# The order of SyncE's transfers in the first heads, and products without a reader on TensorE

## The edit

On SyncE, the store of mask 9 moves behind the loads of head 1's stack, and the store of mask 8 moves behind the stack of head 2. The stores of masks 13 and 14 move from ahead of head 2's stack to behind head 3's, that of mask 15 goes behind head 4's stack, and the loads of the rows of groups 2 and 3 move from heads 3 and 2 to heads 4 and 5. On TensorE, `idle(n, bank)` runs n float32 products of the identity by itself, 128 columns each, into part of a bank that nobody reads: 20, 10, 28, 18 and 24 of them ahead of five steps of the prologue, 22 ahead of `turn_first_bounds`, and 44 between it and head 0. A wait for `v_ready` stands ahead of the 22.

```diff
--- before.py
+++ after.py
@@ -76,6 +76,8 @@
 LAST_HEADS = [b for a, b in BUNCHES]
 
 ROW_BLOCK = {HEAD_ORDER[i]: a + b - i for a, b in BUNCHES for i in range(a, b + 1)}
+
+AFTER = {1: (8,), 2: (13, 14), 3: (15,)}
 HALF_TILES = 16
 
 BOUNDS_AT = 10
@@ -483,19 +485,17 @@
                 more = m + 1 < NQ * NH
                 if more and m >= 1:
                     load_mask(m + 1)
-                    if m == 1:
-                        for h in range(13, 15):
-                            store_mask(h)
                     load_stack(sp, m + 1)
                     if i < NH - 1:
                         load_shift(sp, m + 1)
-                if m == 2:
-                    store_mask(15)
+                for h in AFTER.get(m, ()):
+                    store_mask(h)
+                if m == 4:
+                    lnm_stored(sp, 15)
+                    load_x(2)
+                if m == 5:
                     sp.wait_ge(s["val_ready"], 2 * HALF_TILES)
                     load_x(3)
-                if m == 3:
-                    lnm_stored(sp, 15)
-                    load_x(2)
                 if q > 0 and i in (11, 12, 13, 14):
                     store(q - 1, i - 11)
                 for j, c in enumerate(CHAINS[q]):
@@ -563,18 +563,17 @@
             load_x(1)
             store_mask(0)
 
-            store_mask(9)
-
             sp.wait_ge(s["bound_copied"], 1)
             for t in range(T):
                 sp.dma_start(QT[QK_ROWS:ALL_ROWS, 0, :, 128 * t:128 * t + 128],
                              CB4[T * head_of(0) + t:T * head_of(0) + t + 1, :, :, :]).then_inc(s["first_shift"], 16)
+
+
             load_stack(sp, 1)
-            store_mask(10)
+            store_mask(9)
             load_shift(sp, 1)
-            store_mask(11)
-            store_mask(12)
-            store_mask(8)
+            for h in range(10, 13):
+                store_mask(h)
             for m in range(NQ * NH):
                 head(m)
             for j in range(QB):
@@ -1908,15 +1907,24 @@
             if COPIES > 1:
                 pe.wait_ge(s["trig_more1"], 96 * (COPIES - 1))
 
-            steps = [(0, turn_xn, 0), (0, project_q, 0), (0, turn_xn, 1), (0, project_k, 0), (0, project_v, 0),
-                     (0, project_q, 1), (0, norms_k, 0), (0, norms_q, 0),
-                     (2, project_k, 1), (1, turn_xn, 2), (1, project_v, 1), (0, project_q, 2), (1, norms_k, 1),
-                     (1, norms_q, 1),
-                     (1, project_k, 2), (1, turn_xn, 3), (1, project_v, 2), (0, project_q, 3), (1, norms_k, 2),
-                     (2, norms_q, 2),
-                     (1, project_k, 3), (1, project_v, 3), (0, norms_k, 3), (0, norms_q, 3)]
+
+
+            def idle(n, bank):
+                for _ in range(n):
+                    pe.matmul(bank[:, 384:512], IDENT[:, :], IDENT[:, :], start=True, stop=True)
+
+            pe.wait_ge(s["o_zero"], 1)
+
+            steps = [(20, 0, turn_xn, 0), (10, 0, project_q, 0), (0, 0, turn_xn, 1), (0, 0, project_k, 0),
+                     (28, 0, project_v, 0), (0, 0, project_q, 1), (0, 0, norms_k, 0), (18, 0, norms_q, 0),
+                     (0, 2, project_k, 1), (0, 1, turn_xn, 2), (0, 1, project_v, 1), (0, 0, project_q, 2),
+                     (0, 1, norms_k, 1), (0, 1, norms_q, 1),
+                     (0, 1, project_k, 2), (0, 1, turn_xn, 3), (0, 1, project_v, 2), (0, 0, project_q, 3),
+                     (0, 1, norms_k, 2), (0, 2, norms_q, 2),
+                     (0, 1, project_k, 3), (0, 1, project_v, 3), (0, 0, norms_k, 3), (24, 0, norms_q, 3)]
             t = HALF_TILES + 2
-            for tiles, what, j in steps:
+            for fill, tiles, what, j in steps:
+                idle(fill, R_PS if what is norms_q else O_PS)
                 for _ in range(tiles):
                     val(t)
                     t = t + 1
@@ -1924,7 +1932,10 @@
                     norms_k(0, j, 0)
                 else:
                     what(0, j)
+            pe.wait_ge(s["v_ready"], QB)
+            idle(22, F_PS)
             turn_first_bounds()
+            idle(44, F_PS)
             for q in range(NQ):
                 attention(q)
             last = NQ * NH - 1
```

## The computation

```python
def ffn(x):                              # 128x128 weight
    xd = quantize_fp6(layernorm(x))      # blocks of 32 columns, one scale each
    wd = quantize_fp6(weight)
    return xd @ wd.T + bias
def attention(x):                        # 16 heads of 8 columns
    Q, K, V = projections of layernorm(x)
    val = sin(pq)cos(pk) + sin(pk)cos(pz) + sin(pz)cos(pq) - threshold
    mask = sigmoid(val / temperature)    # [head, 512, 512], same for all sequences
    scores = Q @ K.T / sqrt(8) + 0.3 * log(mask + 1e-6)
    return softmax(scores) @ V @ Wo + bo
x = x + 0.5 * ffn(x)
x = x + attention(x)
x = x + 0.5 * ffn(x)
```

## Where the time went without the edit

| | before |
|---|---|
| median of 3 runs | 866.96 us |
| the profiled execution | 868.58 us, span 866.7 us |
| TensorE busy | 730.6 us, 84% |
| ScalarE busy | 645.3 us, 74% |
| VectorE busy | 560.7 us, 65% |
| chain that ended last | TensorE 48%, VectorE 23%, ScalarE 14%, issue 10%, DMA 2% |

### Profiler output for the unedited kernel

How to read it: one execution, slowest core, us unless ns; L and a number is a source line. 1 busy time by engine, 2 the same in 40 slices (tenths; PEclk the granted TensorE clock), 3 DMA queues, 4 the chain that set the end, 5 groups by cost and what they waited for, 6 DMA issues and landing times.

```text
span 866.7 us, 12515 instructions
## 1 busy us (share of the span) xinstructions
PE 730.6 (84%) x4195; PEld 247.8 (29%) x4195; DVE 560.7 (65%) x1385; ACT 645.3 (74%) x759; POOL 190.4 (22%) x163
## 2 busy tenths in 40 slices
PE   0575727899998999999999999999998998999935
PEld 0142311232232323332332233223311331331224
DVE  8968877466999646899774466886433457332274
ACT  1557596588887888878878888887888887888711
POOL 0405662003344203163140031441200002000011
PEclk9995956899999999999999999999999999999986
DMA  5527769874666674756867548668675556456101
GB/s 148 123 83 316 251 201 364 257 221 134 216 221 197 196 216 152 214 174 165 261 192 238 166 123 233 204 170 252 202 231 182 173 172 195 142 185 212 43 0 54
DMA packets 56075, 162.08 MB, mean 187 GB/s; under 512 B 14130, under 2 KB 24506, under 8 KB 45586
## 3 DMA queue, kind: packets, MB, share of 16 engines
q1 hardware_dynamic: 51780, 154.37, 58.0%
q0 software_dynamic: 1776, 5.93, 2.1%
q10 hardware_dynamic: 2446, 0.89, 0.5%
HBM read 117.86 MB, written 43.29 MB: 186 GB/s over the span
## 4 chain that ended last, share of the span: by engine, by line
PE 48%; DVE 23%; ACT 14%; issue 10%; DMA 2%; SPq 1%; POOL 1%; DVEq 0%; ACTq 0%; POOLq 0%
PE S_PS L1687 18%; PE O_PS L1705 17%; ACT BIG L803 10%; DVE S_PS L1254 7%; PE F_PS L1586 4%; PE F_PS L1581 2%; DMA BIG<-shift_rows 1%; ACT BIG L851 1%; PE R_PS L1715 1%; PE P_PS L1623 1%; DVE ST L981 1%; DVE SC L1091 1%; DVE BIG L1081 1%; PE P_PS L1581 1%; PE P_PS L1586 1%
## 5 line engine op out<-in xcount | busy, mean ns | idle before, releaser
L803 ACT ACTIVATE BIG<-S_PS 128x1024 f32<-128x1024 f32 x512 | 507.9, 1023 | 125.3 <-PE S_PS L1687 122.4
L1687 PE MATMUL S_PS<-BIG 98*128 98x512 bf16 x1024 | 313.0, 390 | 46.5 <-DVE S_PS L1254 19.7
L1254 DVE COPY S_PS<-BIG 128x512 f32<-128x512 f32 x256 | 159.6, 687 | 183.7 <-ACT BIG L803 181.5
L1705 PE MATMUL O_PS<-BIG,VXP 128*18 128x512 f32 (+2 forms) x2048 | 271.8, 604 | 0.0
L1687 PEld LDWEIGHTS S_PS<-BIG 98*128 98x128 bf16 x1024 | 79.2, 98 | 315.2 <-ACT BIG L803 138.6
L629 POOL TENSOR_TENSOR XDT<-PART 128x512 bf16<-128x512 f32 x24 | 28.8, 1200 | 296.2 <-ACT PART L766 296.2
L1705 PEld LDWEIGHTS O_PS<-BIG,VXP 128*18 128x18 f32 (+2 forms) x2048 | 34.3, 95 | 99.8 <-issue 96.0
L606 POOL TENSOR_TENSOR X<-X,BFH 128x512 f32<-128x512 f32 x16 | 24.0, 1527 | 146.6 <-DVE BIG L1081 117.2
L844 ACT ACTIVATE BIG<-S_PS,TEMP 128x1024 f32<-128x1024 f32 x32 | 34.2, 1111 | 20.2 <-PE S_PS L1880 19.6
L606 POOL TENSOR_TENSOR BIG<-BIG,BFH 128x512 f32<-128x512 f32 x16 | 19.9, 1274 | 122.9 <-DVE BIG L1081 110.9
L645 POOL TENSOR_TENSOR PART<-PART 128x512 bf16<-128x512 f32 x28 | 36.5, 1305 | 37.0 <-DVE PART L1162 37.0
(11 more groups left out here) (197 smaller groups left out, 745.2 us busy)
## 6 DMA issues: line engine op xcount, KB each, us to landing
BIG<-ln_masks SPq DMA_DIRECT2D x62, 1024.0 KB, 6.3
ln_masks<-BIG SPq DMA_DIRECT2D x16, 1024.0 KB, 6.2
BIG<-q_parts SPq DMA_DIRECT2D x63, 192.0 KB
BIG<-k_parts SPq DMA_DIRECT2D x63, 144.0 KB
BIG<-q_parts SPq DMA_DIRECT2D x63, 128.0 KB
q_parts<-PART SPq DMA_DIRECT2D x9, 768.0 KB, 3.8
k_parts<-PART SPq DMA_DIRECT2D x18, 384.0 KB, 4.4
BIG<-k_parts SPq DMA_DIRECT2D x63, 96.0 KB
```

The source lines that it names most:

```text
L803: act.activation(E[:, m % 2, j, 2 * pair:2 * pair + 2, :], S_PS[:, pair, :, :], ACT.Exp, scale=LOG_WEIGHT)\
L1254: ve.tensor_copy(S_PS[:, pair, i, :], LNM[:, slot, 2 * pair + i, :]).then_inc(s["seeded"], 1)
L1687: mm = pe.matmul(S_PS[:, pair, i, :], KT[0:ALL_ROWS, slot, K_COL[j], 128 * kb:128 * kb + 128], QT[0:ALL_ROWS, slot, j, :], start=False, st ...
L1705: mm = pe.matmul(O_PS[32 * j:32 * j + ahead + HD + 1, :], VXP[:, slot_of(n), at - ahead:at + HD + 1], E[:, m % 2, j, kb, :], start=kb == 0 ...
```

## A guess before measuring

The prediction took head 2's wait for its shift rows as the limit, then VectorE's mask copy. It subtracted 4 us for head 2's earlier start and 1 us for the clock: 867 - 4 - 1 = 862 us, range 857.5 to 865.8.

## Measured

About level: a run takes 0.4% less time than it did.

| | before | after |
|---|---|---|
| median of 20 runs | 867.05 us (864.03 to 872.7) | 864.25 us (859.91 to 868.05) |
| ratio to before | | 0.996, 95% interval 0.9942 to 0.9978 |
| span of the profiled execution | 866.7 us | 863.9 us |

The gain is 2.8 us, in the medians as in the two spans. Single runs of either kernel spread over 8 us, so only the ratio over all runs carries it.

A forecast was written before the change was run, and what follows sets the result against it.

The forecast's parts named there:

- The main cause: Ahead of head 2: moving three 1 MB stores ends the transfer wait for shift rows; taken alone, frees about 5 us.
- VectorE's interval: Heads 1 to 2: VectorE needs 13.6 to 14.9 us from the start of head 1's mask copy to head 2's copy's end.
- The forecast's start of head 2: Head 2 was to start at 150.5 to 151.5 us, 4 us early, with head 1's mask copy starting near 137.3 us.
- The products: Prologue: products without a reader hold the clock up but cost time; head 0 starts about 2.5 us late.
- the 1 to 2 us given back: Prologue, 60 to 90 us: a higher clock, where it was 0.50 to 0.7, should give back 1 to 2 us.
- The 1 us from the clock ahead of head 2: A TensorE clock that falls less ahead of head 2 gives about 1 us more.
- The gain that should last: Behind head 2 TensorE and ScalarE set the pace; the gain should last, as moved stores and input loads have slack.

## Afterwards

### Why the prediction was right in the main, and the steps that missed

The forecast was 862.0 us with a range of 857.5 to 865.8 us, faster. The time is 864.25 us against 867.05 us, ratio 0.996 (0.9942 to 0.9978): a gain of 2.8 us where 5 were forecast.

**The main cause, right.** The forecast said that the wait of head 2 for its shift rows, 7.55 us behind mask stores in a full queue, would go, and that VectorE's mask copy would be the next limit. In the changed kernel head 2 starts at 150.09 us instead of 154.90 us, and what ends its wait is that copy. The cause of the gain is SyncE's new order of transfers: with that order and none of the 166 products the ratio is 0.995 (0.9932 to 0.9969), with the products and the old order 1.0085 (1.0058 to 1.0113). The Trainium skill, "DMA: Bandwidth & Descriptors", section "Queues, rings and completion order", says that each DMA engine takes the descriptors of a ring in their order. The trace agrees: the shift rows of head 2, 8 KB, took 12.48 us from their issue before, and with the new order alone TensorE's wait for them ended 7.59 us after they were issued at 140.46 us.

**VectorE's interval, right in kind, and firmer than forecast.** The forecast took 13.6 to 14.9 us from the start of head 1's mask copy to the end of head 2's, so that a higher clock could shorten it by 1.3 us. It didn't: in all eight profiled kernels head 2's copy starts 12.39 to 12.42 us behind head 1's and takes 2.47 us, 14.9 us in all. TensorE's mean clock in head 1 was 0.70 before (135.8 to 147.4 us), 0.84 after (137.7 to 148.6 us) and between these in the others. VectorE's work for group 1 lies between the two copies, with one wait of 0.8 to 1.3 us for ScalarE in it. So a higher clock in head 1 was worth nothing for the start of head 2. The forecast's start of head 2, 150.5 to 151.5 us, doesn't follow from its own terms: 137.3 us and 13.6 to 14.9 us give 150.9 to 152.2 us. It came out near the measured 150.09 us because TensorE starts some 0.8 us behind the start of the copy and not at its end.

**The products, missed.** The forecast had head 0 about 2.5 us late, with 1 to 2 us given back by a higher clock between 60 and 90 us. Head 0 was 3.3 us late (129.61 against 126.32 us). The 3.3 us is the small end: in the five profiled kernels without the last 66 products, the 22 and the 44 just ahead of head 0, head 0 started at 123.66 to 126.32 us, and in the three with them at 129.61 to 132.28 us. The step that failed is the 1 to 2 us given back. At the third set of query norms the changed kernel was 3.8 us ahead (101.48 against 105.30 us). But of the two other kernels that have the first 100 products, one was at 102.57 us there and the other at 105.55 us, and the five kernels without the first 100 products were at 103.10 to 106.36 us, so one profile doesn't show that the products gave this lead. Nor did it last. In the changed kernel the clock fell to half at 102 us, where it had stayed at 1.00 before, and with 24 products put ahead of the last norms these came at 113.73 us, against 114.16 us before. Over the eight kernels they came at 113.44 to 116.41 us with the first 100 products and at 111.95 to 115.02 us without them: nothing was won. The full clock in head 0 did give something back. From the start of head 0 to head 1's mask copy it took 7.24 us in the changed kernel and 8.61 us before: 1.4 us, less than the 3.3 us by which head 0 was late.

**The 1 us from the clock ahead of head 2, missed.** The forecast added 1 us for a clock that falls less there. From head 2's mask copy to head 3's the changed kernel took 11.03 us, and the kernel with the new order and no products took the same 11.03 us. With the three stores moved and no products it was 9.69 us, and with the last 66 products 9.70 us: whether the clock fell in head 2 didn't go with the products in these profiles.

The products together brought nothing that the runs can tell from zero under the new order: the whole change has 0.996, the order alone 0.995. The order with the last 66 products alone has 0.9985. Under the old order they cost 0.85%.

**The gain that should last, missed.** The forecast said that the moved stores and input loads have slack. They have it for a lead of 4.57 us, which held to 0.01 us from head 3 to head 13. They don't for more: with the last 66 products taken out, head 3's copy led by 9.64 us, and waits of 1.40, 0.50, 0.90 and 1.08 us for shift rows at the starts of heads 4, 5, 6 and 7 took part of it, with the DMA engines busy 0.91 to 1.02 of the time from 160 to 200 us; the ratio was 0.997. The slack itself is a part of the change: with the stores of masks 8, 13 and 14 moved, and the store of mask 15 and the input loads left at their old places, head 2 started at 145.93 us, but head 4 then waited 5.24 us, and the ratio was 0.9982. With only the rest of the order and these three stores in place it was 1.0031. Neither half of the new order shows a gain clear of its interval; both together do.

**What the clock took later.** In the profiled execution 1.6 us of the lead of 4.57 us went around 280 us, where the clock was at 0.50 for some 3 us in a stretch that had run at 1.00 before. This is most of what separates the 5 us forecast from the 2.8 us measured, and no term of the forecast stood for it. The products aren't needed for it: five of the eight profiled kernels lost 1.3 to 1.7 us there, two of them without any product (the three stores moved alone, and the rest of the order alone), while the new order alone and the products alone did not. What brings it is open, and so is how often it comes in the executions that weren't profiled.

Open too: whether the later stores of masks 9 and 15 or the later loads of the group rows matter more, since none was moved singly. The products alone cost 4.3 us in the medians and only 2.1 us between the profiled executions; the profiled one was the fastest of its six (870.68 against a median of 872.46 us), so what the slower ones lost isn't seen.

### What to carry to other kernels

A transfer of 8 KB can hold the critical engine when megabytes that nobody waits for stand ahead of it in its queue: issue the loads that are due first, and count what is moved on the queue of the stages it is moved to, or the wait only changes its place (here from head 2 to head 4). Before products are added to hold TensorE's clock, look for what limits the stages whose clock is low: where another engine's interval sets the next start, a higher clock buys nothing (here 0.84 instead of 0.70 in head 1), and products placed ahead of a step on the path delay it once they fill more than the gap. And compare a mark of one profile with the same mark of several kernels that share the work ahead of it: here such marks scattered by 3 us, more than the whole gain.

### What the runs showed of the hardware that wasn't expected

- The clock of the same work differed from one profiled execution to the next. Around 280 us, behind a wait of 1.40 us, it stayed at 1.00 in three of the eight kernels and fell to 0.50 in five. Around 94 us it fell in the kernel with the rest of the order alone, whose TensorE program is that of the kernel before, where it stayed at 1.00:

```profile
96.48 1.02 PE L1627 MATMUL P_PS<-PART,WK 128*128 128x512 f32 x2
...
95.61 1.91 PE L1627 MATMUL P_PS<-PART,WK 128*128 128x512 f32 x2
```

  The first line is the kernel before, the second the rest of the order alone. In the changed kernel the clock fell to half at 102 us, after 40 us at full clock and waits of 2.19 and 1.23 us in the last twelve, while before, with the same two waits, it held there. With the last 66 products alone, it fell at 135 us in the middle of head 0, some 3.5 us behind 88 records without a gap. The Trainium skill, "TensorE: Matmul & The Clock Gate", section "What's actually happening", says that the same kernel meets the gate in different phases from run to run; the two executions of the same TensorE program agree with that.
- What half clock at the start of head 2 costs: the mask copies of heads 2 and 3 were 11.03 us apart with a clock of 0.83 in 150 to 160 us (the whole change) and 9.69 us apart at 1.00 (the order with the first 100 products), 1.34 us.
- A float32 product of 128 by 128 with 128 columns takes 0.23 us in an unbroken row of 44 (10.09 us) at full clock.
